# Expert stages that gather their rows by token number, and narrow attentions with one VectorE stretch a batch

### What is the reference?

```python
n = layernorm(x)
p = softmax(n @ router)                      # E experts
top_p, top_e = top_k(p, K)
y = sum(top_p[k] * expert(top_e[k], n) for k in range(K)) (+ shared(n))
x = x + tanh(g_ffn[layer]) * y
# layer 0: E=15 K=3 hidden 256, shared, ReLU   layer 1: E=8 K=2 hidden 704, shared, SiLU gate
# layer 2: E=8 K=2 hidden 1024, no shared, at most 640 tokens an expert, inner norm
# layer 3: E=8 K=2 hidden 1024, shared, GELU
```

### What was edited?

Expert stages: ScalarE's queue stores the normalized tiles to a DRAM array `rows_n`. When the slots are known, VectorE writes, four tiles at a time, two one-hot arrays per token and choice (its place in a block, and its block, this one weighted by lane and by tile number); TensorE sums their products into the token number of every slot. GpSimd then gathers each block of 128 rows from `rows_n` by these numbers into one of RB buffers (two in the third stage, three elsewhere), and the SyncE queue stores the buffer to `rows_x`. A read of `rows_x` waits for its own blocks alone. The first eight gathers come first; two stand behind each further weight piece that fills an empty slot; the others follow, and then the pieces that reuse a slot. The zeroing of `rows_x` is gone.

Narrow attentions: the sum of a batch's expert rows and its statistics stand in one stretch of VectorE (before: with K=3 in five pieces over several steps). The key projection and key turns of the first batch come later. GpSimd instead of VectorE clears the query tile and writes the diagonal masks, and adds the output bias after the attention's output instead of before it; the moments wait for that.

```diff
+    hot_step = mask_step + 1 + (8 + 3 * K - 1) // PER if PER else -1
+    n_ring = (R - EARLY) * NG * NS
+    GATHERS = [range(min(a, NB), min(z, NB)) for a, z in [(0, 8), *((8 + 2 * j, 10 + 2 * j) for j in range(n_ring)), (8 + 2 * n_ring, NB)]]
+    RB = 2 if inner_norm else 3
...
             @block.sync
-                if inner_norm:
-                    sp.wait_ge(scattered, 16 * T * K)
-                for u in range(U0, len(pieces)):
+                def store_rows(b):
+                    sp.wait_ge(gathered[b % RB], 16 * (b // RB + 1))
+                    sp.dma_start(rows_x[b * P:(b + 1) * P, :], held[:, b % RB, :]).then_inc(kept[b % RB], 16)
+                for u in range(U0, min(U0 + NRAW, R * UE)):
+                    load_piece(u)
+                for b in GATHERS[0]:
+                    store_rows(b)
+                for j, u in enumerate(range(U0, R * UE)):
+                    if u + NRAW < R * UE:
+                        load_piece(u + NRAW)
+                    for b in GATHERS[1 + j]:
+                        store_rows(b)
+                for b in GATHERS[-1]:
+                    store_rows(b)
                 sp.wait_ge(routed, 1)
+                for u in range(R * UE, len(pieces)):
...
             @block.gpsimd
+                def gather(b):
+                    if b >= RB:
+                        pool.wait_ge(kept[b % RB], 16 * (b // RB))
+                    pool.indirect_dma_start(out=held[:, b % RB, :], out_offset=None, in_=rows_n[0:N, :],
+                                            in_offset=bass.IndirectOffsetOnAxis(ap=ids[:, b:b + 1], axis=0)).then_inc(gathered[b % RB], 16)
+                pool.wait_ge(stored, 32)
+                pool.wait_ge(ids_ready, 1)
+                for b in GATHERS[0]:
+                    gather(b)
                 pool.wait_ge(routed, 1)
-                for t in range(T):
-                    for k in range(K):
-                        pool.indirect_dma_start(out=rows_x[0:ROWS, :], ..., in_=n_all[:, t, :], ...).then_inc(scattered, 16)
-                for u in range(U0, len(pieces)):
+                for j, u in enumerate(range(U0, R * UE)):
+                    split_piece(u)
+                    for b in GATHERS[1 + j]:
+                        gather(b)
+                for b in GATHERS[-1]:
+                    gather(b)
+                for u in range(R * UE, len(pieces)):
                     split_piece(u)
...
             @block.tensor
+                def number_rows(g):
+                    pe.wait_ge(hot_ready, g + 1)
+                    for t in range(4):
+                        for k in range(K):
+                            mm = pe.matmul(small[:, 0:2 * NB], hot_w[:, t, k, :], hot_b[:, t, k, :, :].rearrange("p h b -> p (h b)"),
+                                           start=(g + t + k == 0), stop=(4 * g + t == T - 1 and k == K - 1))
+                    mm.then_inc(ids_turned, 1)
...
             @block.scalar
+                    for row in range(b - SE, b - SE + n):
+                        act.wait_ge(kept[row % RB], 16 * (row // RB + 1))
                     act.dma_start(xr[q % XB][:, 0:n, :], rows_x[a:a + n * P, :]...).then_inc(x_in[q % XB], 16)
...
+                    act.dma_start(rows_n[8 * g * P:(8 * g + 8) * P, :]..., n_all[:, 8 * g:8 * g + 8, :]).then_inc(stored, 16)
...
-                    act.wait_ge(scattered, 16 * T * K)
...
             @block.vector
+                    for g in range(4):
+                        q4 = slice(4 * g, 4 * g + 4)
+                        if g >= 1:
+                            v.wait_ge(ids_turned, g)
+                        v.tensor_tensor(hot_b[:, :, :, 0, :]..., base_f[:, q4, :]..., G["iota_b"][:, 0:NB]..., ALU.is_equal)
+                        v.tensor_tensor(hot_w[:, :, :, :]..., slot_f[:, q4, :]..., G["iota_w"][:, :]..., ALU.is_equal)
+                        v.drain()
+                        for t in range(4):
+                            v.tensor_scalar(hot_b[:, t, :, 1, :], hot_b[:, t, :, 0, :], float(4 * g + t), None, ALU.mult)
+                        v.drain()
+                        v.tensor_scalar(hot_b[:, :, :, 0, :]..., G["lane"][:, 0:1], None, ALU.mult)
+                        v.drain().then_inc(hot_ready, 1)
+                        yield "hot"
...
# narrow attention
-    TAKE = {}
-    for b in range(B):
-        for q, piece in enumerate([*range(K), "stats", "means"]):
-            off = -20 if K == 2 else (-21, -20, -19, -16, -16)[q] if b == 2 else (-26, -25, -19, -16, -16)[q]
-            at = (-29, -11)[b] if b < 2 else 16 * (b - 1) + off
-            TAKE.setdefault(at, []).append((b, piece))
+    TAKE = [-27, -11, *(16 * (b - 1) - 20 for b in range(2, B))]
...
+                def take_rows(b):
+                    v.wait_ge(rows_in, 16 * TB * K * (b + 1))
+                    for k in range(K):
+                        for t in range(TB):
+                            v.scalar_tensor_tensor(x[:, at, :], gath[:, t, k, :], G["p_k"][k][:, at:at + 1], x[:, at, :], ALU.mult, ALU.add)
+                        v.drain()
+                    v.drain().then_inc(rows_used, 1)
+                    ... bn_stats and bn_aggr of the batch's tiles ...
+                    ins.then_inc(mv_ready, 1)
...
                 def add_bias(b):
+                    pool.wait_ge(x_done, b + 1)
```

More of the change, by code:

```diff
@@ L197, in moe_phase @@
         nblk, nsl = early("nblk", [P, NR]), early("nsl", [P, NR])
+        spare = early("spare", [P, T, E]) if inner_norm else t2
+        slot_f, base_f, idf = (y[:, :, :].rearrange("p t e -> p (t e)")[:, 0:n] for y, n in ((spare, T * K), (ex, T * K), (lg, NB)))
+        slot_f, base_f = (y.rearrange("p (t k) -> p t k", k=K) for y in (slot_f, base_f))
+        ids = sb("ids", [P, NB], I32)
+        if inner_norm:
+            hot = early("hot", [P, 4 * K * (P // 2 + NB)])
         assert lent[0] <= WC
@@ L204, in moe_phase @@
         TURNS, SUMS = [2, 4, 6, 8], [*range(10, 26, 2)]
-        xr = [sb(f"xr{q}", [P, PB, D]) for q in range(XB)]
+        xr_all = sb("xr", [P, XB, PB, D])
+        xr = [xr_all[:, q, :, :] for q in range(XB)]
+        if not inner_norm:
+            hot = xr_all[:, :, :, :].rearrange("p q t d -> p (q t d)")[:, 0:4 * K * (P // 2 + NB)]
+        hot_w = hot[:, 0:4 * K * P // 2].bitcast(BF16).rearrange("p (t k w) -> p t k w", k=K, w=P)
+        hot_b = hot[:, 4 * K * P // 2:].bitcast(BF16).rearrange("p (t k h b) -> p t k h b", k=K, h=2, b=NB)
         xf = [sb(f"xf{q}", [P, KC, P]) for q in range(2)] if inner_norm else None
@@ L227, in moe_phase @@
         y_out = [sem(f"y_out{q}") for q in range(2)]
-        scattered, xt_ready, xT_hi, xT_lo, gu_ready, act_done, h_done, t_ready, hT_hi, hT_lo, dn_done, y_added, y_copied = (
-            sem(s) for s in ("scattered", "xt_ready", "xT_hi", "xT_lo", "gu_ready", "act_done", "h_done",
+        stored, hot_ready, ids_turned, ids_ready = (sem(s) for s in ("stored", "hot_ready", "ids_turned", "ids_ready"))
+        gathered, kept = ([sem(f"{n}{q}") for q in range(RB)] for n in ("gathered", "kept"))
+        held = sb("held", [P, RB, D])
+        xt_ready, xT_hi, xT_lo, gu_ready, act_done, h_done, t_ready, hT_hi, hT_lo, dn_done, y_added, y_copied = (
+            sem(s) for s in ("xt_ready", "xT_hi", "xT_lo", "gu_ready", "act_done", "h_done",
                              "t_ready", "hT_hi", "hT_lo", "dn_done", "y_added", "y_copied"))
@@ L469, in _ @@
                     ranks()
+                    for g in range(4):
+                        number_rows(g)
                 for b in range(XL):
@@ L483, in _ @@
                         ranks()
+                    if PER and 0 < i - hot_step <= 4:
+                        number_rows(i - hot_step - 1)
                     if 0 <= i - 1 < NI:
@@ L759, in route @@
                         yield
+                    v.tensor_scalar(slot_w[:, :, :], slot_w[:, :, :], sh, sh, ALU.logical_shift_right, ALU.logical_shift_left)
+                    v.drain()
+                    v.tensor_copy(base_f[:, :, :], slot_w[:, :, :])
+                    v.drain()
+                    v.tensor_tensor(slot_f[:, :, :], slot_f[:, :, :], base_f[:, :, :], ALU.subtract)
+                    v.drain()
+                    yield
+                    for g in range(4):
+                        q4 = slice(4 * g, 4 * g + 4)
+                        if g >= 1:
+                            v.wait_ge(ids_turned, g)
+                        v.tensor_tensor(hot_b[:, :, :, 0, :].rearrange("p t k b -> p (t k) b"),
+                                        base_f[:, q4, :].rearrange("p t k -> p (t k)").rearrange("p (c o) -> p c o", o=1).broadcast_to([P, 4 * K, NB]),
+                                        G["iota_b"][:, 0:NB].rearrange("p (o b) -> p o b", o=1).broadcast_to([P, 4 * K, NB]), ALU.is_equal)
+                        v.tensor_tensor(hot_w[:, :, :, :].rearrange("p t k w -> p (t k) w"),
```

(123 more changed lines are left out.)

34 lines of the change are left out of this document (15 added, 19 removed).

### Where does the old version spend its time?

How to read it: one execution, slowest core, us unless ns; L and a number is a source line. 1 busy time by engine, 2 the same in 40 slices (tenths; PEclk the granted TensorE clock), 3 DMA queues, 4 the chain that set the end, 5 groups by cost and what they waited for, 6 DMA issues and landing times. The chain is left out here.

```text
span 3166.2 us, 56191 instructions
## 1 busy us (share of the span) xinstructions
PE 2645.2 (84%) x18098; PEld 2424.9 (77%) x18098; DVE 1593.6 (50%) x3641; ACT 1267.4 (40%) x3114; POOL 1251.3 (40%) x1190
## 2 busy tenths in 40 slices
PE   4674469489989999959997189999799999789997
PEld 4564468489988888859997178887799988778887
DVE  3665545556544444446662234443777877322234
ACT  3222134234344333325454034443567767333332
POOL 0012462465421856033203555550455453283323
PEclk9786689677798999979996589999999999799999
DMA  3031244211000434111001233331000000132322
GB/s 115 1 133 48 74 149 149 68 35 35 25 20 13 138 112 133 45 50 41 29 9 41 75 100 110 110 100 41 21 14 27 13 13 8 50 127 88 114 66 89
DMA packets 128102, 208.00 MB, mean 66 GB/s; under 512 B 16576, under 2 KB 88412, under 8 KB 127728
## 3 DMA queue, kind: packets, MB, share of 16 engines
q1 hardware_dynamic: 63920, 119.94, 12.3%
q10 hardware_dynamic: 50064, 47.18, 4.6%
q0 software_dynamic: 13872, 37.66, 3.7%
HBM read 147.67 MB, written 57.02 MB: 65 GB/s over the span
## 5 line engine op out<-in xcount | busy, mean ns | idle before, releaser
L535 ACT ACTIVATE moe_act<-moe_gu 128x256 f32<-128x256 f32 (+1 forms) x431 | 189.8, 440 | 620.8 <-PE moe_gu L95 620.8
L93 PE MATMUL moe_gu<-moe_whi,moe_xThi 128*128 (+2 forms) x1018 | 410.4, 403 | 13.8 <-POOL moe_wlo L320 13.6
L93 PE MATMUL moe_yp<-moe_whi,moe_hThi 128*128 (+1 forms) x1238 | 393.5, 318 | 5.9 <-DVE moe_hTlo L821 5.6
L95 PE MATMUL moe_gu<-moe_whi,moe_xTlo 128*128 (+2 forms) x1018 | 391.2, 384 | 0.0
L94 PE MATMUL moe_gu<-moe_wlo,moe_xThi 128*128 (+2 forms) x1018 | 390.3, 383 | 0.0
L320 POOL TENSOR_TENSOR moe_wlo<-moe_raw,moe_whi 128x768 fp32r<-128x768 f32 (+1 forms) x174 | 350.4, 2014 | 37.8 <-issue 13.8
L95 PE MATMUL moe_yp<-moe_whi,moe_hTlo 128*128 (+1 forms) x1238 | 348.8, 282 | 0.0
L94 PE MATMUL moe_yp<-moe_wlo,moe_hThi 128*128 (+1 forms) x1238 | 348.7, 282 | 0.0
L821 DVE TENSOR_TENSOR moe_hTlo<-moe_tp,moe_hThi 128x256 fp32r<-128x256 f32 (+1 forms) x431 | 210.4, 488 | 238.6 <-ACT moe_hThi L541 236.8
L805 DVE TENSOR_TENSOR moe_h<-moe_act,moe_gu 128x256 f32<-128x256 f32 x321 | 134.9, 420 | 373.3 <-ACT moe_act L535 358.6
L318 POOL CAST moe_whi<-moe_raw 128x768 fp32r<-128x768 f32 (+1 forms) x174 | 156.2, 898 | 326.1 <-DMA moe_raw<-in_moe_w 325.6
(11 more groups left out here) (476 smaller groups left out, 6933.8 us busy)
## 6 DMA issues: line engine op xcount, KB each, us to landing
moe_raw<-in_moe_w SPq DMA_DIRECT2D x118, 384.0 KB, 3.2
moe_raw<-in_moe_w SPq DMA_DIRECT2D x56, 512.0 KB, 4.4
moe_xr<-rows_x ACTq DMA_DIRECT2D x69, 256.0 KB, 2.8
rows_y<-moe_y ACTq DMA_DIRECT2D x69, 256.0 KB, 2.1
rows_x<-att_zeros SPq DMA_DIRECT2D x16, 512.0 KB, 6.4
att_cT_hi<-ctxT_hi SPq DMA_DIRECT2D x24, 256.0 KB, 2.7
att_cT_lo<-ctxT_lo SPq DMA_DIRECT2D x24, 256.0 KB, 3.1
moe_xr<-rows_x ACTq DMA_DIRECT2D x41, 128.0 KB, 2.1
```

Of the source, the lines that this page charges most:

```text
L93: pe.matmul(out, lhs[0], rhs[0], start=first, stop=False, **kw)
L95: return pe.matmul(out, lhs[1], rhs[0], start=False, stop=last, **kw)
L535: act.activation(act_sb[i % 2][:, :], gu[i % 2][:, 0:HC], func).then_inc(act_done, 1)
```

### What were the times without the change?

| what | before |
|---|---|
| profiled execution | 3167.95 us, span 3166.2 us |
| TensorE busy | 2645.2 us (84%) |
| VectorE, ScalarE, GpSimd busy | 1593.6, 1267.4, 1251.3 us |
| granted TensorE clock, mean | 0.887 |
| 353 to 440 us (first expert stage) | TensorE busy 47.54 of 87.00 us, GpSimd 67.38 us |
| 1115 to 1140 us (second) | TensorE busy 25.00 of 25.00 us |
| 1760 to 1805 us (third) | TensorE busy 0.00 of 45.00 us, granted clock 0.50 |
| 2800 to 2850 us (fourth) | TensorE busy 36.86 of 50.00 us |

### What was predicted before the run?

The prediction took TensorE to set the pace in the expert stages, waiting where rows are regrouped. From 3173 us it added 18 (first stage), 4 (second), 8 (third), -5 (fourth) and 17 (narrow attentions): 3215 us, range 3160 to 3285.

### Faster or slower?

The edit cost 3.3% of the run time.

The changed kernel takes 3283.33 us (median of 10 runs, 3275.93 to 3305.18) against 3196.47 us before (10 runs, 3165.66 to 3221.59): a ratio of 1.0327, interval 1.0281 to 1.0374. It is slower by 3.3%. The forecast was 3215 us from 3173, slower by 1.3%. The profiled executions (3167.95 us before, 3264.77 after) differ by 97 us; the one of before is among its quickest.

What follows compares the result with a forecast made beforehand.

Steps and rivals of the forecast that it cites:

- the charge for late weights: First and third expert stages: weight pieces reusing a slot come behind all gathers; 15 us charged to the first, 22 the third.
- a gain of 5 in the fourth: Fourth expert stage: weights arrive earlier than before, saving 5 us.
- The supply: When pieces reusing a slot can start: behind all 62 or 39 gathers, after 130 us (first stage) and 120 us (third).
- the one-hot rounds: Expert stages: four VectorE-TensorE rounds before any gather, exposed for 28 us (first) and 18 us (third), perhaps 4 us elsewhere.
- 40 us of scatter: Third expert stage: 40 us out; 18 us of rounds plus some 8 for first gather, store and load in; 14 saved.
- the wait for rows in the first: First expert stage: about 25 us of waits for rows read back go, against 28 us of rounds coming in.
- one VectorE stretch of some 4 us a batch: Narrow attention with three copies: one VectorE burst delays the row maxima by 1.5 us a batch, 12 us in all.
- later key turns and the tail: Narrow attentions: key turns that come later and the end of the stage add 5 us.
- The strongest way to faster: Gathers keep up with GpSimd's issue, no weight is late, attention bursts hide: 37 and 12 us drop out, time near 3166 us.

### Why was the prediction wrong, and where it was right?

**The main cause is the place of the gathers ahead of the late weights.** An expert's weights come in pieces, and a piece that reuses a slot is loaded by SyncE's queue behind all stores of gathered rows of its stage, and split by GpSimd behind all 39 or 62 gathers. Both go at the pace of the gathers' buffers, not of their issue. TensorE's waits for split weights rise from 13.6 to 153.6 us. With the gathers and stores spread between those pieces, at a pace that keeps rows ahead for this input (and in the first stage each piece loaded before its rows are stored), and everything else as changed, the kernel took 3176.34 us, a ratio of 0.9967, against 3283.33 us and 1.0327: about 107 us, more than the whole loss of 87 us. The change would have been level without it. Which of the two streams held the pieces longer is not shown, since gathers and stores were moved together.

**The step that failed: the charge for late weights.** The forecast saw that pieces which reuse a slot come behind all gathers, and put it at 15 us in the first stage and 22 in the third, nothing in the second, and a gain of 5 in the fourth. Measured waits, after less before: 53.1, 53.0, 18.5 and 15.3 us. The supply had been sized well: gathers end 144 us after the first one in the first stage (130 forecast) and 111 us in the third (120 forecast), where the ring of two buffers passes a pair every 4.8 to 6.0 us. The demand had not been sized at all. In the third stage TensorE starts on rows at 1836 us and stands at 1896: the first two experts have five blocks and one for this input, so the third expert's weights were wanted after 60 us. They came 54 us later, at 1950. In the first stage it had used 25 blocks of the experts in its slots by 479 us and resumed at 531.8. A lateness is a difference of two times, and the forecast had worked out one.

**Right in two stages, short in the other two: the one-hot rounds.** Forecast at 18 us in the third stage, 28 in the first and 4 in the two with shared tiles together; TensorE's waits for them are 18.8, 23.1 and, in those two, 5.6 and 7.3 us. Added alone to the kernel before they cost 2.8%, 79 us by the medians, where the forecast had 50: in the stages with shared tiles they cost 21 and 24 us, and there they also put off the scatter, by 20 and 23 us. They are the second cost of the change, and with the gathers in the better order these two stages are still 20.5 and 10.9 us longer than before.

**Right, the rows.** The forecast took out 40 us of scatter in the third stage and the wait for rows in the first. The wait for rows read back falls from 57.9 to 8.4 us in the third and from 34.5 us to none in the first. The gathers do what they are for; their order spends it.

**Wrong in sign, the attentions.** The forecast charged 12 us for one VectorE stretch of some 4 us a batch, and 5 for later key turns and the tail. The changed attentions alone made the kernel 1.3% faster (3148.16 us), and the one stretch alone brought the rotary attention to 341.1 us, from 354.3 to 360.6 us in three traces with the old pieces. TensorE does wait longer for the row maxima there, 14.3 us against 9.3, 0.6 us a batch where 1.5 had been charged; but its idle time in the stage is as before, 51.4 us against 52.5, and the busy time of the same instructions falls from 308.06 to 289.70 us, at a granted clock over the stage of 0.82 (0.83 to 0.85 with the whole change) against 0.78 and 0.79 with the pieces. The forecast read the wait and not the clock. Why the clock is higher is not settled by these runs.

**The sum.** The order of the gathers costs about 107 us, the rounds 79, the attentions give back 41 (1.28% of 3196); the net of 87 us leaves some 58 us for rows that come earlier. That is a remainder, since each part was measured beside other neighbours. Set beside the forecast's own terms, late weights were short by 75 us (32 forecast, with the 5 of gain) and the rounds by 29, while the attentions, charged 17 us and giving back 41, hid 58 of it. That the forecast, 42 us slower, came as near to 87 as it did is in part luck. The strongest way to faster that it named, weights never late, was worth far more than the 37 us given to it.

### What carries over to other kernels?

Before work is put ahead of something else in an in-order stream, work out two times for what stands behind: when it can now start, and when its reader first needs it; with routed experts the second depends on how few blocks the resident experts have, not on the mean. A ring of two or three buffers paces its engine by the round trip through memory (here, where nothing else stands between the gathers, 2.0 us a block with three buffers and 2.6 with two, against 1.25 from issue to issue), and every task behind it, of that engine and of the queue that stores the buffers, inherits the pace. And in a pipelined attention compare the granted clock of a stage beside its waits: here TensorE's idle time was the same in both arrangements (52.5 and 51.4 us), and the gain lay in its busy time.

### What did the runs show of the hardware?

The row sum of the rotary attention, one VectorE instruction with two SBUF inputs and the same shape in both kernels, took 472 to 1519 ns in the kernel before and 477 to 486 ns with its pieces in one stretch and nothing else changed (700 to 860 us, ns min/median/max). Before:

```profile
L2000 DVE SCALAR_TENSOR_TENSOR g_x<-att_gath,g_p,g_x x24: 472/714/1519, 702.3 to 842.4; 128x256 f32<-128x256 f32 x24
```

With the one stretch alone:

```profile
L2000 DVE SCALAR_TENSOR_TENSOR g_x<-att_gath,g_p,g_x x24: 477/482/486, 700.5 to 812.2; 128x256 f32<-128x256 f32 x24
```

The only thing moved is when it runs against the other engines. The Trainium skill, page "SBUF — State Buffer", section "SBUF: two separate sides", says that a VectorE instruction with two SBUF inputs and a GpSimd instruction that reads SBUF exclude each other for the whole instruction. The trace agrees for the most part. Of the 48 row sums of this attention in the kernel before, the ten that met no tensor instruction of GpSimd took 476 to 485 ns, and all 22 that took over 520 ns ran beside one. Seventeen of these began behind a GpSimd TENSOR_TENSOR and ended 0.28 to 0.29 us after it, such as this pair (start us, duration us):

```profile
825.18 1.30 POOL L1704 TENSOR_TENSOR att_turn<-att_qf,att_cs 128x512 f32<-128x512 f32 x1 [3.34 <-DVEq L2030]
825.25 1.52 DVE L2000 SCALAR_TENSOR_TENSOR g_x<-att_gath,g_p,g_x 128x256 f32<-128x256 f32 x1 [0.28 <-issue]
```

The other five, 590 to 715 ns, ran beside a GpSimd TENSOR_SCALAR and ended before it did, which exclusion for the whole instruction does not give. With the whole change, 12 of the 48 are still stretched and the stage gains as much, so the stage's gain does not hang on these instructions.

A gather landed 3.0 us after its issue and a store of 128 KB 2.4 us, both medians. The Trainium skill, page "DMA: Bandwidth & Descriptors", section "Anatomy of one DMA — SWDGE (gpsimd) path", gives a fixed cost near 2 us for a transfer on GpSimd's path; the trace lies above that, with 2.7 us at the least and 3.0 at the median for a gather of 128 rows. A gather and a store, 5.4 us together, are near the 4.8 to 6.0 us that a pair took with two buffers.

The same second narrow attention, instruction for instruction, took 329.5 to 354.4 us in four traces, at granted clocks of 0.87 down to 0.80. A difference between two single traces below that size says nothing of a change; the rotary attention's counts because three traces with the old pieces (354.3 to 360.6 us) and five with one stretch (339.4 to 344.3) do not overlap.
